# The edge stage of graph attention: straight-line code for all blocks, or a hardware loop over most of them

## The diff under test

`periods` no longer gives 54 integers. It gives the first two, then opens a loop instruction (`Fori`) of (52 - 4) / 3 = 16 turns whose body holds three periods, one for each row buffer, and then gives the last four. A period in the loop is a `Block`, the loop's register with a constant c; `Group` then builds block number, group number and turn as register expressions, so that waits, table addresses and column offsets that depend on them are computed by each engine's registers. Buffer and bank choices stay constants, since the body covers all three buffers. The order of the work in each engine is as before.

```diff
--- before.py
+++ after.py
@@ -1931,7 +1931,18 @@
 
         def periods(eng):
 
-            return range(BLOCKS + 2)
+            for n in (0, 1):
+                yield n
+            with eng.Fori(0, (BLOCKS - 4) // BUFS) as it:
+                for c in range(BUFS):
+                    yield Block(it, c)
+            for n in range(BLOCKS - 2, BLOCKS + 2):
+                yield n
+
+        class Block:
+
+            def __init__(self, it, c):
+                self.it, self.c = it, c
 
         class Group:
 
@@ -1939,9 +1950,14 @@
                 q += by
                 self.q = q % GB
                 shift = q // GB
-                n += shift
-                self.n, self.u, self.turn = n, n % BUFS, n // BUFS
-                self.live = 0 <= n < BLOCKS
+                if isinstance(n, int):
+                    n += shift
+                    self.n, self.u, self.turn = n, n % BUFS, n // BUFS
+                    self.live = 0 <= n < BLOCKS
+                else:
+                    c = n.c + 2 + shift
+                    self.n, self.u, self.turn = n.it * BUFS + c, c % BUFS, n.it + c // BUFS
+                    self.live = True
                 self.g = self.n * GB + self.q
                 self.slot = self.u * GB + self.q
                 self.b = (self.u * GB + self.q) % 2
```

## What the kernel has to compute

```python
ep = ef @ We + be                                          # edge features, 64 -> 32
scores = einsum('ehd,ehd->eh', q[dst], k[src] + ep[:, None, :]) * scale
scores = scores * ew[:, None]
m = segment_max(scores, dst)
ex = exp(scores - m[dst])
s = segment_sum(ex, dst)
attn = ex / s[dst]
out = segment_sum(attn[:, :, None] * v[src], dst)
```

## The kernel as it stood

| | |
|---|---|
| median of three runs | 6673.41 us (6669.26 to 6677.31) |
| time of the profiled execution | 6677.31 us |
| its span in the profile | 6675.7 us |
| instructions in the profile | 91741 |
| mean granted TensorE clock over the span | 0.797 |
| busy over the whole span | TensorE 68%, VectorE 65%, GpSimd 63%, ScalarE 38% |
| in the attention edge stage, 5000 to 5900 us | TensorE 777.6 us, VectorE 828.6 us, ScalarE 586.5 us, GpSimd 650.9 us of 900 |
| DMA instruction queues (two) | 87 packets, 1.43 MB and 221 packets, 1.80 MB |

### Profiler output for the unedited kernel

How to read it: one execution, slowest core, us unless ns; L and a number is a source line. 1 busy time by engine, 2 the same in 40 slices (tenths; PEclk the granted TensorE clock), 3 DMA queues, 4 the chain that set the end, 5 groups by cost and what they waited for, 6 DMA issues and landing times. The chain is left out here.

```text
span 6675.7 us, 91741 instructions
## 1 busy us (share of the span) xinstructions
PE 4514.5 (68%) x17764; PEld 3394.7 (51%) x17765; DVE 4353.9 (65%) x10677; ACT 2507.8 (38%) x7211; POOL 4207.5 (63%) x3750
## 2 busy tenths in 40 slices
PE   5466767605555556655555555558788888888899
PEld 4344444403333434544444444435566767666688
DVE  3477777787666666844444444445699999999554
ACT  0134433433333332222222222212366666666443
POOL 0677777517777772378888888841677777777110
PEclk8778877757777778977777777779788888888899
DMA  5444544346666661167777777764666666666100
GB/s 183 134 131 131 132 132 132 85 128 210 200 201 201 201 198 52 56 102 104 104 104 104 104 104 105 103 150 161 182 186 189 187 182 192 187 189 182 37 32 29
DMA packets 646102, 921.79 MB, mean 138 GB/s; under 512 B 93665, under 2 KB 502625, under 8 KB 645794
## 3 DMA queue, kind: packets, MB, share of 16 engines
q0 software_dynamic: 277536, 586.87, 38.6%
q1 hardware_dynamic: 348818, 311.90, 16.1%
q10 hardware_dynamic: 19440, 19.79, 0.9%
HBM read 742.43 MB, written 175.77 MB: 138 GB/s over the span
## 5 line engine op out<-in xcount | busy, mean ns | idle before, releaser
L1660 POOL DMA_INDIRECT gcn<-c_update,c_target x832 | 1319.8, 1586 | 276.5 <-issue 218.1
L2006 POOL DMA_INDIRECT s_rows<-kv,s_idx x832 | 803.4, 966 | 402.5 <-issue 206.7
L1296 PE MATMUL psum<-g_rows,g_onehot 128*128 x1664 | 622.3, 537 | 614.2 <-ACT g_rows L1205 520.3
L669 POOL DMA_INDIRECT e_rows<-hrow,e_idx x832 | 814.3, 979 | 253.4 <-issue 235.4
L1182 POOL DMA_INDIRECT g_rows<-x,g_idx x784 | 786.7, 1003 | 248.2 <-issue 222.8
L1296 PEld LDWEIGHTS psum<-g_rows,g_onehot 128*128 128x128 f32 x1664 | 417.3, 265 | 819.2 <-issue 745.2
L1608 PE MATMUL psum<-c_same,c_onehot 128*128 128x128 f32 x1664 | 362.9, 386 | 657.6 <-DVEq L1586 657.6
L732 PE MATMUL psum<-e_rows,e_onehot 128*128 128x265 f32 x1664 | 589.5, 510 | 165.9 <-DVE e_rows L809 84.0
L1608 PEld LDWEIGHTS psum<-c_same,c_onehot 128*128 128x128 f32 x1664 | 309.2, 278 | 759.3 <-DVEq L1586 426.6
L1618 PE MATMUL psum<-support,c_mix 128*128 x1664 | 586.6, 517 | 0.0
L2093 PE MATMUL psum<-queries_sums,s_spread 128*128 x1664 | 534.6, 477 | 32.1 <-DVE s_rows L2192 32.1
(11 more groups left out here) (354 smaller groups left out, 9087.6 us busy)
## 6 DMA issues: line engine op xcount, KB each, us to landing
g_attr<-in_edge_attr SPq DMA_DIRECT2D x196, 512.0 KB
c_srow<-rows_src SPq DMA_DIRECT2D x208, 256.0 KB
e_drow<-rows_dloc SPq DMA_DIRECT2D x208, 128.0 KB
s_drow<-rows_dloc SPq DMA_DIRECT2D x208, 128.0 KB
s_feat<-in_edge_feat SPq DMA_DIRECT2D x832, 32.0 KB
n_sums<-gcn SPq DMA_DIRECT2D x100, 256.0 KB
e_rows<-hrow,e_idx POOLq DMA_INDIRECT x832
gcn<-c_update,c_target POOLq DMA_INDIRECT x832
```

Source lines behind the costliest of these rows:

```text
L669: pool.indirect_dma_start(rows[u][:, s, 0:D + H], None, k.hrow, bass.IndirectOffsetOnAxis(ap=idx[u][:, s:s + 1], axis=0)).then_inc(gathere ...
L1296: pe.matmul(k.psum[:, s, 0:D], onehot[q % 2][:, s, :], rows[:, bass.ds(m[q % 2 * GROUP + s], 1), :].rearrange("p o d -> p (o d)"), start=T ...
L1660: pool.indirect_dma_start(k.gcn[a], bass.IndirectOffsetOnAxis(ap=target[q][:, a:a + 1], axis=0), update[q][:, a, :], None, compute_op=ALU. ...
L2006: pool.indirect_dma_start(rows[at.u][:, st, 0:2 * D], None, k.kv, bass.IndirectOffsetOnAxis(ap=idx[at.u][:, st:st + 1], axis=0)).then_inc( ...
```

## Expected

The prediction took VectorE to set the pace of the attention edge stage. It summed 6673 us + 56 (turns) + 4 (register work, other engines) - 5 (scans escaping GpSimd) = 6728 us, between 6698 and 6772 us.

## On the chip

Run time went up by 0.64%.

| | before | after |
|---|---|---|
| median | 6671.35 us (6669.26 to 6677.31, 4 runs) | 6713.67 us (6706.17 to 6722.78, 4 runs) |
| span of the profiled execution | 6675.7 us | 6719.0 us |
| instructions in the profile | 91741 | 96996 |

The ratio is 1.0064, with a 95% interval of 1.0049 to 1.008: 42.3 us more by the medians. It lies in the changed stage. From the first to the last forward scan of the stage (51 blocks on VectorE) the kernel before takes 1457.4 us and the changed one 1498.7 us, 41.3 us more.

A forecast was written before the change was run, and what follows sets the result against it.

The forecast's parts named there:

- What bounds the stage: Attention edge stage, 900 us window: VectorE sets the pace, waiting 58.6 us for TensorE, while TensorE waits 96.7 us for VectorE's scan.
- No fetching gap in the straight-line code: Attention edge stage: none of VectorE's waits is put down to issue, so a shorter program could give nothing back.
- The price of a turn: VectorE in the edge stage: 3.5 us a turn, read from the first edge stage's loop, 16 turns, 56 us added whole.
- Register work and the other engines' turns: Edge stage: TensorE's and GpSimd's turns mostly hidden in their waits; 4 us in all sticks out, register work included.
- What comes back: VectorE's backward scans: a shifted phase behind each turn saves 1.5 us in some of sixteen blocks, an estimated 5 us.
- The strongest way to a faster kernel: All 50 or so backward scans escape GpSimd, saving 75 us less 56 us of turns: 6654 us; chance of faster 0.07.
- The upper bound: Edge stage: GpSimd's and TensorE's turns come one behind another instead of together, 16 x 5.7 = 91 us, giving 6765 us.

## Afterwards

### Why the forecast of a slower kernel held, and where its sum was off

**The main cause.** The loop makes VectorE, which sets the pace of this stage, stop for 3.9 us at each of 15 jumps back, 58.7 us; 17 us come back in other places, and 42 us remain. With the loop on VectorE alone the kernel took 6712.07 us, with the loop on the four other engines alone 6680.43 us, beside 6672.59 us for straight-line code. The changed kernel took 6713.67 us beside 6671.35 us. The two parts cost 39.5 us (31 to 51) and 7.8 us (1 to 14), the whole 42.3 us (33 to 53), so they add up within what these runs can tell.

**What bounds the stage: right.** The prediction read from the waits that VectorE sets the pace, since TensorE waited 96.7 us of a 900 us stretch for VectorE's scan and VectorE 58.6 us for TensorE. An idle engine's stop was to be hidden, VectorE's to be paid. That is what the two runs with a divided loop show. With the loop on the four other engines alone, ScalarE stopped for 75.3 us, and its waits for TensorE fell by 81 us against straight-line code.

**No fetching gap in the straight-line code: right.** None of VectorE's waits before was put down to issue, so the forecast gave a shorter program no credit. No run shortened the program without adding jumps. The nearest is a loop body of 24 periods, run twice: it took 6674.67 us beside 6682.01 us, 0.1% less with an interval of 0.01 to 0.19%, and its trace has 9.0 us less busy time on VectorE in this stage, from operations that GpSimd's multiply blocked for less time.

**The price of a turn: right, by measuring it in another stage.** The first edge stage has a loop of the same kind, and there VectorE stood still 10 times for 35.1 us. The forecast took 3.5 us times 16 turns, 56 us; measured were 3.9 us times 15 jumps, 58.7 us (the last turn does not jump). The total came out so close partly by luck, as the price was taken 0.4 us too low and the jumps one too many. The Trainium skill, in "Runtime: NRT & Kernel Launch", section "Instruction fetch mechanics", gives a mechanism: a taken branch whose target is outside the window of fetched pages has to wait for its page. The traces agree in that the stops sit only at the jumps and stay at 57.1 us when VectorE alone has them, and in that the instruction queues then moved 41 packets more than with straight-line code (262 and 87 against 221 and 87), although the program is written shorter. That the fetch is what the 3.9 us consist of isn't shown: no run here varied the size of a body so far that its target would still be in the window.

**Register work and the other engines' turns: right to take them as small.** The two were put at 4 us together. A loop body of 24 periods, run twice, has the register work in all 48 blocks and 96576 instructions; it took 6674.67 us beside 6682.01 us. The whole loop took 1.6 us more than the loop on VectorE alone, less than these runs can tell apart.

**What comes back: the term that was too small.** The forecast put 5 us against the turns, for backward scans that escape GpSimd's multiply; the traces show 17 us. This term makes 12 of the 14 us by which the forecast of 6728 us lies above the 6713.67 us measured. The 4 us for register work and the other engines add to that, as VectorE's sum closes without them; the stops, 3 us dearer than forecast, take off about as much. Between the outermost scans of the stage VectorE's busy time fell by 15.0 us for the same instructions, and its waits for TensorE by 2.1 us. The backward scans alone went from 89.4 to 69.8 us. Each takes either 0.42 us or, where GpSimd's multiply overlaps it, mostly 1.8 to 1.95 us. In the kernel before 9 of 52 were short, in the changed one 19, and 15 of these stand right behind a jump, one behind each, where VectorE arrives some 4 us later in GpSimd's cycle. The forecast saw this mechanism and its 1.5 us, but took three to four scans in sixteen turns where ten more escaped than before, 15 us. It overlooked that the blocked scans would change too: 1.81 us in place of 1.95 us in the changed kernel, some 4.5 us in all. That goes with VectorE's loop in registers, not with the jumps, as it is the same with only two turns and absent with the loop on the other engines alone. The copies of 1x8 elements behind the scan fell by a further 4.9 us, while three small operations rose by 10.9 us together, so part of the blocking only moved. The Trainium skill, in "SBUF — State Buffer", section "SBUF: two separate sides", says that a VectorE instruction with two SBUF inputs and a GpSimd instruction that reads SBUF exclude each other for a whole instruction, and that the one that starts first goes on. The traces agree with the exclusion. In the seven profiles taken, each of the 274 long backward scans, which read two SBUF tiles, is overlapped by a multiply and ends 0.28 to 0.31 us after it, even where one multiply took 3.72 us and the scan 4.39 us; none of the 90 short ones is overlapped. The forward scan, one of whose inputs is in PSUM, was overlapped nine times and stayed at 0.41 us. The order doesn't come out by the starts in the profile, as there the scan that has to wait is shown 0.22 to 0.52 us ahead of the multiply. That the multiply is the cause rests on these overlaps; no run took the multiply away.

**The strongest way to a faster kernel did not come about.** It needed nearly all scans to escape, for 75 us; ten more did. Nor were 75 us to be had, as 9 of the 52 scans were short already, so 43 x 1.5 = 65 us was the most. The upper bound, with the engines' jumps one behind another at 5.7 us, didn't either: the jumps of the others fell into waits.

**What stays open.** With six periods in the loop's body and eight turns the loop cost 12.7 us (8 to 20), less than half of 42. Seven jumps stopped VectorE for 24.4 us, and 10 us of waits for TensorE went away, but profiles of nearly the same program differ by 6 us in this stage. So whether the net cost of a jump falls with fewer turns isn't shown. Which of the alternating short and long blocks (about 27 and 31 us) a stop turns into which was not traced; only the sums are known.

### What to carry to other kernels

Before a stage is put into a hardware loop, or taken out of one, look for a loop that the kernel already has and read the "issue" wait at its jump; multiply it by the number of jumps, one less than the turns, and count it in full only for the engine that the others wait for. A larger body buys most of it back here: 16, 8 and 2 turns over the same work cost 42, 13 and no measurable us. Where two engines block each other, a pause shifts their phase, so part of an added stop may come back, as 17 of 59 us did in this kernel. Before putting a share to it, count in the trace how often the blocked operation is short already.

### What the runs showed of the hardware that was not expected

The stop at a jump differs by engine: in one and the same stage 58.7 us in 15 jumps on VectorE (3.9 us each), on ScalarE 73.5 us in 30 waits, two at each jump (4.9 us a jump). None of these waits is there in straight-line code. A loop with one turn left no register work behind, judging by its count of 91756 instructions. And 4835 more register and branch instructions (91741 to 96576) over five engines, with one jump back on each, cost nothing measurable. A VectorE operation that GpSimd blocks is booked as busy, not as waiting: the changed kernel took 42.3 us longer while VectorE's busy time in the stage fell by 15.0 us.
